# Splitting half of an output projection by heads, and moving its partial rows through a scratch tensor

**Trace summary.** One profiled execution on the slowest core, in us unless ns is written; L12 is line 12 of the kernel. 1 busy time (PEld: TensorE's weight loads), 2 busy tenths in 40 slices (PEclk: granted clock), 3 DMA queues, 4 the chain that ended last, 5 costly groups with the idle time before them and its releaser, 6 DMA issues.

```text
span 2255.7 us, 37554 instructions; the slowest of 8 cores (2240.9 to 2255.7 us)
## 1 busy us (share of the span) xinstructions
PE 2002.6 (89%) x11773; PEld 920.2 (41%) x11960; DVE 1095.7 (49%) x1703; ACT 1109.7 (49%) x1340; POOL 820.0 (36%) x670
## 2 busy tenths in 40 slices
PE   6989999999887767887899999997888899999998
PEld 3444444444333323333344444443333344444443
DVE  5666666665546646666322221115577642222355
ACT  2499999999982147774211211125767531211100
POOL 3458665866623644420110002217442011000443
PEclk9999999999999989899999999999999999999999
DMA  8100000600112341244662214423023466221343
GB/s 237 32 1 11 11 11 2 104 10 20 48 38 85 112 141 47 90 108 131 130 104 38 38 19 102 141 94 122 29 92 105 152 128 105 38 38 19 131 161 129
DMA packets 51946, 177.95 MB, mean 79 GB/s; under 512 B 6704, under 2 KB 7088, under 8 KB 49584
## 3 DMA queue, kind: packets, MB, share of 16 engines
q1 hardware_dynamic: 36640, 124.15, 15.9%
q0 software_dynamic: 15120, 51.39, 13.9%
HBM read 184.95 MB, written 41.95 MB: 101 GB/s over the span
## 4 chain that ended last, share of the span: by engine, by line
PE 71%; DVE 8%; issue 8%; ACT 6%; DMA 3%; POOL 1%; SPq 1%; DVEq 0%; ACTq 0%; POOLq 0%
PE PS L1418 25%; PE PS L1433 13%; PE PS L1277 4%; ACT ARENA L1713 4%; PE PS L1218 3%; PE PS L1242 3%; PE PS L1168 3%; PE PS L1378 3%; PE PS L1169 2%; PE PS L1280 2%; PE PS L1374 2%; PE PS L1255 2%; PE PS L1384 2%; PE PS L1220 1%; DMA spill_x<-ARENA 1%
## 5 line engine op out<-in xcount | busy, mean ns | idle before, releaser
L1418 PE MATMUL PS<-ARENA 128*128 128x512 bf16 x2633 | 580.7, 380 | 6.0 <-DVE ARENA L1524 3.1
L1713 ACT ACTIVATE ARENA<-PS,gbias 128x1024 bf16<-128x1024 f32 x512 | 539.7, 1115 | 61.8 <-PE PS L1169 58.9
L1418 PEld LDWEIGHTS PS<-ARENA 128*128 128x128 bf16 x2688 | 263.0, 98 | 319.5 <-issue 5.8
L1786 ACT ACTIVATE ARENA<-PS,b_s 128x512 f32<-128x512 f32 x168 | 115.2, 687 | 463.9 <-PE PS L1418 463.9
L1524 DVE SCALAR_TENSOR_TENSOR ARENA<-PS,b_s,ARENA 128x512 bf16<-128x512 f32 x168 | 126.1, 751 | 426.6 <-ACT ARENA L1786 426.4
L1433 PE MATMUL PS<-ARENA 128*128 128x512 bf16 x1378 | 305.5, 380 | 5.8 <-DVE ARENA L1518 4.2
L1168 PE MATMUL PS<-ARENA 64*128 64x512 bf16 x512 | 192.0, 375 | 42.0 <-ACT ARENA L1713 37.8
L1433 PEld LDWEIGHTS PS<-ARENA 128*128 128x128 bf16 x1408 | 137.4, 98 | 168.8 <-issue 7.5
L1218 PE MATMUL PS<-ARENA 64*128 64x512 bf16 x512 | 193.0, 377 | 13.5 <-PE PS L1244 5.1
L1220 PE MATMUL PS<-ARENA 64*128 64x512 bf16 x512 | 195.4, 382 | 0.0
L1169 PE MATMUL PS<-ARENA 64*128 64x512 bf16 x512 | 194.4, 380 | 0.0
(11 more groups left out here) (141 smaller groups left out, 3122.5 us busy)
## 6 DMA issues: line engine op xcount, KB each, us to landing
ARENA<-spill_x SPq DMA_DIRECT2D x80, 512.0 KB, 4.1
spill_x<-ARENA SPq DMA_DIRECT2D x64, 512.0 KB, 2.7
ARENA<-l_w POOLq DMA_DIRECT2D x44, 512.0 KB, 6.2
ARENA<-x SPq DMA_DIRECT2D x32, 512.0 KB, 8.0
ARENA<-l_w POOLq DMA_DIRECT2D x44, 256.0 KB, 8.7
ARENA<-xpos SPq DMA_DIRECT2D x8, 1024.0 KB, 7.2
ARENA<-spill_x SPq DMA_DIRECT2D x32, 256.0 KB, 2.9
out<-ARENA SPq DMA_DIRECT2D x16, 512.0 KB, 2.7
```

The costliest lines, as they stand in the source:

```text
L1418: k = e.matmul(bank(2 * p + ag), m.W1[cc % 4][:, c * 256 + ag * 128:c * 256 + ag * 128 + 128], m.XW[b][:, c, :], start=c == 0, stop=c == 7)
L1713: e.activation(exps(u), bank(2 * (u % 2), 2), AF.Exp, bias=gbias[a % 2][:, b:b + 1], scale=GSCALE).then_inc(s.S_exp, 1)
```

**Starting point.**

| | us |
|---|---|
| median of 3 executions | 2257.12 (2254.44 to 2468.86) |
| the profiled execution | 2257.24 |
| its span on the slowest core, core 4 | 2255.7 |
| spans of all cores | 2240.9 to 2255.7 |
| TensorE busy | 2002.6 (89%) |
| VectorE busy | 1095.7 (49%) |
| ScalarE busy | 1109.7 (49%) |
| GpSimd busy | 820.0 (36%) |

**Task.**

```python
x = layernorm(x + attn(x))        # 16 heads of 64, T = 2048, rope, full softmax
x = layernorm(x + ffn(x))         # two layers, below

# attn: y = softmax(q k^T / 8) v, heads side by side; returns y @ wo_w + wo_b
# ffn, each of DEPTH = 2 layers (8 heads of 64, window 512):
h = shift_token(x)                # second half of the features one token later
q, k, v = split(h @ wqkv)         # l2norm, scales, rotary with xpos tables
x = x + local_attention(q, k, v) @ wo
h = layernorm(shift_token(x))
a, g = split(h @ w1 + b1)
x = x + (a * gelu(g)) @ w2 + b2
```

**Patch.** The 16 W jobs of rows 1024 to 2047 (tiles 8 to 15) are split by heads. The products with head pairs 0 to 3 become jobs U of 4 products; they are queued from 20 steps after the start of pair 4 on and run as links of the half-job chain during the attention. Their results are added to x in four buffers ZU and stored to a scratch tensor, spill_u. W of these tiles keeps the 4 products with head pairs 4 to 7, and its XR buffers are loaded from spill_u instead of x. The loads of the first four residual tiles into XR stand ahead of the stores of the last three U tiles in the DMA queue. The first half of WO is free after the W of tile 7, and TAB[1] is loaded there at that point, no longer behind the last W. The weights LQK load in pair 7, where they loaded in pair 4. K and Q of later windows may be chosen once tile 10 is normed (before: 15), the X transposes are queued 3 steps after the norm outside the paced part (before: 5 or 6), K of the pair after next is queued 8 steps ahead (before: 5), V is put ahead of K and Q from chunk 17 on, and the two small ScalarE operations of the softmax bias stand ahead of the step's exponential. The buffers P4 and P5 change place at pair 7, where they did so at pair 4.

```diff
@@ -159,7 +159,7 @@
-MM = {"V": 8, "K": 8, "Q": 8, "s": 1, "W": 8, "X": 8, "v": 8, "k": 8, "q": 8, "o": 4, "h": 8, "Y": 8}
+MM = {"V": 8, "K": 8, "Q": 8, "s": 1, "U": 4, "W": 8, "X": 8, "v": 8, "k": 8, "q": 8, "o": 4, "h": 8, "Y": 8}
 STEP, REACH = 1.07, 0.6
 TURNED = 5.5
@@ -175,6 +175,11 @@
     if w > 0:
         return LAYER_TILES
     return [LAYER_TILES[0], LAYER_TILES[1], LAYER_TILES[2][:1]]
+
+
+def length(job):
+
+    return 4 if job[0] == "W" and job[2] >= 8 else MM[job[0]]
 class Plan:
...
@@ -228,18 +233,18 @@
     def choose(self, now, paced):
         heads = [i for i, (ready, job) in enumerate(self.queue) if ready <= now
-                 and (job[0] not in "kq" or job[2] == 0 or 15 in self.normed)
+                 and (job[0] not in "kq" or job[2] == 0 or 10 in self.normed)
                  and (job[0] != "W" or job[2] < 4 or self.normed.get(job[2] - 4, now) + 4 <= now)]
         held = self.hold.get(self.half, 0) > now
         if not paced:
             if self.half is not None:
                 return ("two", None)
             return ("one", heads[0]) if heads else None
-        for kinds in ("sX",) if held else ("sX", "KQ", "VW"):
+        for kinds in ("sX",) if held else ("sX", "V", "KQ", "WU") if len(self.chunks) > 16 else ("sX", "KQ", "VWU"):
             i = next((i for i in heads if self.queue[i][1][0] in kinds), None)
             if i is not None and self.free(self.queue[i][1], now):
                 return ("one" if kinds == "sX" else "two", i)
-        if self.half is not None and not held and not any(job[0] in "KQVW" and ready <= now + 3 for ready, job in self.queue):
+        if self.half is not None and not held and not any(job[0] in "KQVWU" and ready <= now + 3 for ready, job in self.queue):
             return ("two", None)
         return None
@@ -299,9 +304,9 @@
                 if what[0] == "two":
                     if job is not None:
                         self.half_bank[job] = self.bank(job)
-                    self.open = ["two", self.half, job, 0, 8]
+                    self.open = ["two", self.half, job, 0, max(length(j) for j in (self.half, job) if j is not None)]
                 else:
-                    self.open = ["one", len(self.jobs), None, 0, MM[job[0]]]
+                    self.open = ["one", len(self.jobs), None, 0, length(job)]
                     self.banks.append(self.bank(job))
                     self.jobs.append(job)
             what, g, job, m0, end = self.open
...
@@ -343,7 +349,7 @@
                 s.ex.append(("L2", stage, t))
                 if stage == 0:
                     self.normed[t] = now
-                self.push(kind, l, t, 0, now + (2 if t >= 12 and kind == "h" else 6 if kind == "X" and t < 7 else 5 if kind == "X" else 3))
+                self.push(kind, l, t, 0, now + (2 if t >= 12 and kind == "h" else 6 if kind == "X" and paced else 3))
         if not paced or not self.queue and any(self.units[u][0] == 31 and self.units[u][3] for u in s.av):
             s.late = self.early_work(now, False)
         self.steps.append(s)
@@ -356,16 +362,17 @@
         return s
     def mm_left(self):
-        return (sum(2 if j[0] in "hX" else MM[j[0]] for _, j in self.queue)
+        return (sum(2 if j[0] in "hX" else length(j) for _, j in self.queue)
                 + (self.open[4] - self.open[3] if self.open else 0))
     def follow(self, job, now):
         kind, l, a, b = job
         if kind == "s" and b == 3:
+            end = max(now + 1, self.ends[a])
             self.later[now + 1].append(("G0", 0, a))
-            self.later[now + 3].append(("G1", 0, a))
-            self.later[now + 4].append(("G2", 0, a))
+            self.later[min(now + 4, end)].append(("G1", 0, a))
+            self.later[min(now + 4, end)].append(("G2", 0, a))
         elif kind == "W" and b == 1:
             self.later[now + 1].append(("L1", 0, a))
             self.later[now + 1].append(("LA", 0, a))
@@ -430,10 +437,15 @@
             if p < 4:
                 for t in range(max(5, 4 + 3 * p), 7 + 3 * p):
                     self.push("V", 0, t, 1)
+            if p == 4:
+                for t in range(8, NT):
+                    for h in range(2):
+                        self.push("U", 0, t, h, self.now() + 20)
+            self.ends[p + 1] = self.now() + 64
             if p + 2 < NP:
                 end = self.now() + 64
                 self.hold["K", 0, p + 2, 0] = end
-                self.push("K", 0, p + 2, 0, end - 5)
+                self.push("K", 0, p + 2, 0, end - 8)
             self.pairs([(p, j) for j in range(4)])
         for p, j in ((7, 0), (7, 1), (7, 2), (7, 3)):
             n = len(self.chunks)
...
@@ -717,6 +730,7 @@
         m.R = [at(195 + 2 * i, 512, F32) for i in range(2)]
         m.BV = at(199, D, F32)
+        m.ZU = [at(35 + 4 * i, D, F32) for i in range(4)]
         m.LQK = at(35, NF * D, BF16)
         m.LV = at(51, NF * 512, BF16)
         m.LO = at(59, 4 * D, BF16)
...
@@ -776,8 +792,8 @@
             if k < 3:
                 return m.P[k]
             if k == 4:
-                return P5[int(a >= 4)]
-            return P4[2 if kind == "l" else int(a >= 4)]
+                return P5[int(a == NP - 1)]
+            return P4[2 if kind == "l" else int(a == NP - 1)]
         def job_done(e, *job):
@@ -847,20 +863,35 @@
             for l in range(2):
                 e.dma_start(out=spill_x1[l][0:1, 512:1024], in_=dins["zrow"]).then_inc(s.D_z, 16)
-            e.wait_ge(s.T_av, 384)
-            e.dma_start(out=m.TAB[0], in_=dins["xpos"][0]).then_inc(s.D_tab0, 16)
-            job_done(e, "Q", 0, NP - 1, 3)
-            e.dma_start(out=m.BO, in_=dins["bo"]).then_inc(s.D_bo, 16)
-            e.wait_ge(s.P_rb, 112)
-            for t in range(4):
-                e.dma_start(out=m.XR[t], in_=X[t * 128:(t + 1) * 128, :]).then_inc(D_xr[t], 16)
+            e.wait_ge(s.T_av, 256)
+            for t in range(8, 12):
+                e.dma_start(out=m.ZU[t % 4], in_=X[t * 128:(t + 1) * 128, :]).then_inc(D_u[t % 4], 16)
+            for t in range(8, NT):
+                if t == 13:
+                    e.wait_ge(s.T_av, 384)
+                    e.dma_start(out=m.TAB[0], in_=dins["xpos"][0]).then_inc(s.D_tab0, 16)
+                    job_done(e, "Q", 0, NP - 1, 3)
+                    e.dma_start(out=m.BO, in_=dins["bo"]).then_inc(s.D_bo, 16)
+                    e.wait_ge(s.P_rb, 112)
+                    for i in range(4):
+                        e.dma_start(out=m.XR[i], in_=X[i * 128:(i + 1) * 128, :]).then_inc(D_xr[i], 16)
+                e.wait_ge(s.V_pj, evicted[INDEX[("U", 0, t, 1)]][1])
+                e.dma_start(out=spill_u[t * 128:(t + 1) * 128, :], in_=m.ZU[t % 4]).then_inc(D_us[t % 4], 16)
+                if t + 4 < NT:
+                    e.wait_ge(D_us[t % 4], 16)
+                    e.dma_start(out=m.ZU[t % 4], in_=X[(t + 4) * 128:(t + 5) * 128, :]).then_inc(D_u[t % 4], 16)
             for t in range(NT):
                 e.wait_ge(s.V_ln, ln_index(0, t) + 1)
                 e.dma_start(out=spill_x2[t * 128:(t + 1) * 128, :], in_=m.XR[t % 4]).then_inc(D_st[t % 4], 16)
                 if t + 4 < NT:
                     e.wait_ge(s.P_xb, t + 1)
                     e.wait_ge(D_st[t % 4], 16 * (t // 4 + 1))
-                    e.dma_start(out=m.XR[t % 4], in_=X[(t + 4) * 128:(t + 5) * 128, :]).then_inc(D_xr[t % 4], 16)
+                    e.dma_start(out=m.XR[t % 4], in_=(X if t + 4 < 8 else spill_u)[(t + 4) * 128:(t + 5) * 128, :]).then_inc(D_xr[t % 4], 16)
+                if t == 7:
+                    for i in range(4):
+                        e.wait_ge(D_us[i], 32)
+                    job_done(e, "W", 0, 7, 1)
+                    e.dma_start(out=m.TAB[1], in_=dins["xpos"][1]).then_inc(D_tab[1], 16)
             for l in range(2):
                 sync_layer(e, l)
             for i in range(4):
@@ -874,7 +905,7 @@
                 e.wait_ge(s.P_xr, 16)
             else:
                 after_w2(e, 0)
-            for w in (1, 2):
+            for w in (2,) if l == 0 else (1, 2):
                 e.dma_start(out=m.TAB[w], in_=dins["xpos"][w]).then_inc(D_tab[w], 16)
             if l == 0:
@@ -959,12 +990,16 @@
                     kind, l, a, b = CHUNKS[n]
                     if kind == "g" and b == 0 and i == 3:
                         gpsimd_weights(e, a)
-                    if kind == "g" and a == NP - 1 and b == 0 and i == 6:
+                    if kind == "g" and a == NP - 1 and b == 1 and i == 3:
+                        for t in range(4):
+                            e.wait_ge(D_us[t], 32)
+                        e.dma_start(out=m.LQK, in_=dins["l0_wqk"]).then_inc(s.D_lw, 16)
+                    if kind == "g" and a == NP - 1 and b == 0 and i == 11:
                         for t in range(4):
                             e.wait_ge(s.D_bo, 16)
                             e.wait_ge(D_xr[t], 16)
```

(49 more changed lines are left out.)

**Effect.** About level: a run takes 0.49% less time than it did.

| | before | after |
|---|---|---|
| median time, us | 2257.12 | 2243.96 |
| range of the five runs, us | 2254.44 to 2468.86 | 2243.24 to 2244.61 |
| profiled execution / its span, us | 2257.24 / 2255.7 | 2243.24 / 2241.7 |
| ratio of the undisturbed runs | | 0.9951 (0.994 to 0.9962) |

The change is 0.5% faster: 13 us by the medians, 11 by the ratio.

A forecast was written before the change was run, and what follows sets the result against it. It took the attention as bound by ScalarE's exponentials, TensorE hardly behind, and no engine as full after it. 2257 - 10 (stretch after the attention) - 14 (table stall) + 4 (attention) = 2237 us, 2222 to 2254 in 8 of 10 cases.

The forecast's parts named there:

- the stretch after the attention: From the attention's end up to 800 us: 64 products leave, the stretch shrinks only in part, 10 us gained.
- the table loaded early: At 810 to 830 us: with the table loaded after the W of tile 7, most of a stall goes, 14 us gained.
- 15 to 27 us of TensorE work leave: After the attention: taking 64 products out removes 15 to 27 us of TensorE work, by full-clock and low-clock prices.
- no engine is full: After the attention, up to 800 us: W jobs, norms and first window's products wait in turn; TensorE 14.76 of 20 us.
- The price of the products: Seven products take 1.69 us at full clock; the 64 returning in the attention are about 15 us of TensorE work.
- the term named: In the attention: the 64 products return as half-jobs, with 16 more VectorE additions; 4 us lost.
- The forecast's other side: Attention exponentials delayed in full (15 us), both gains shrink to some 5 us: about 2267 us; no separate chance given.

**Why the time was in the range, and where the sum was wrong.**

The prediction was 2237 us (2222 to 2254), within 2%; the time is 2243.96. It was a sum of three terms: 10 us gained in the stretch after the attention by the 64 products that leave it, 14 us gained by the table loaded early, and 4 us lost in the attention to the same products. The main causes of the measured 13 us are these, in us at the median core: the order of the row tiles' transposes (the stretch between the last exponential and the last W addition is 14.6 shorter), the early table (11.5 gained at the start of the feed-forward part), and an attention that takes 10.7 longer.

**The stretch after the attention: size near, reason wrong.** The step that failed is "15 to 27 us of TensorE work leave", taken as what shortens the stretch. It did shrink, from 94.4 to 79.8 us. But with the W products of the upper eight tiles issued twice, which puts back as many products as the split removed, it took 80.4 us and the kernel 2244.06. And with no product split at all, the kernel before with its transposes queued 3 steps after the norm instead of 5 or 6 took 77.5 us for the stretch and 2246.5 us in all, ratio to before 0.9958 (0.9939 to 0.9976). The pace was set by a chain in the plan: a tile is normed only after the transposes of the tile two back, and the tile four further on uses its buffer only after its norm. So an earlier transpose lets every later tile come earlier. In the kernel before, tile 8 was ready for its transposes at 750.1 us, when its bf16 copy had been made, and they ran at 757.8. With that one number changed in it the copy was made at 738.1 and they ran at 738.2; in the whole change it was made at 747.7 and they ran at 748.8. The changed kernel with the later transposes put back was not measured: that the order is the cause there too is inferred from these two runs together. The prediction saw that "no engine is full" there, TensorE at 14.76 and VectorE at 12.83 of 20 us, and still priced the gain in TensorE time. Such a row says that an order or a latency binds, and the diff held an order that changed. The price of the products was a little high as well: 0.24 us each came from seven recorded in 1.69 us, and in the kernel after eight take 1.73, 0.22 each, so 64 are 14 us and not 15.

**The table: the mechanism right, the size near.** The forecast charged 14 us to a wait for a table that is loaded behind the last W. That wait, 18.8 us of GpSimd and 15.7 us of TensorE, vanished. With the load put back behind the last W they waited 14.6 and 8.7 us again, the feed-forward part started 11.5 us later (some 2 of these arose in the attention, where nothing of the plan differs), and the kernel took 2255.16 us, ratio to before 0.9998 (0.9988 to 1.0008). What was not seen is that the wait has a second cure: with only the transposes moved, the last W came 16 us earlier and other jobs lay behind it, and nothing waited for the table although it was loaded in its old place.

**The attention: the term named was fair, another was missing.** The sum charged 4 us for the split products. With them left out of the computation the last exponential started 5.3 us earlier and the kernel took 2236.17 us, 8 less, of which 2.7 had arisen by the start of the feed-forward part (what moves the later part, 1209 to 1217 us long under one plan, is not known). But the attention grew by 10.7, and 5.4 of that stays without them. Part of it is an edit that looked like a rewrite: a loop condition that had been evaluated again after each pop was evaluated once. It moves a product with the values one step later, into a step in which TensorE already has three products of a job. With that line put back, three pairs that have no split work went from 75.3, 75.3 and 75.4 us back to 74.6, 74.5 and 74.5, and the last exponential came 2.7 us earlier. The effect was in plain sight in ScalarE's timeline: two exponentials in a row that had waited 0.50 and 0.18 us for their scores waited 0.73 and 0.51. The other 2.7 us or so were not separated; they lie in pairs 4 to 7. The split itself costs unevenly: the jobs placed in pairs 4 and 5 were free within 0.1 us a pair, since gaps were there, while the six that ended in pair 7's first 12 steps made that pair 6.3 us longer (5 to 8, as the same plan of that pair took 87.5 to 89.8 us in three kernels).

**The sum.** 10.7 instead of 4 lost in the attention, 14.6 instead of 10 gained behind it, and the early table worth 11.5 instead of 14. Together they make 15.4 us; the feed-forward part starts 16.2 us earlier (1037.0 to 1020.8), and 13 us reached the end of the slowest core, against 20 forecast. The forecast fell in its range partly because the errors have opposite signs.

**The forecast's other side**, 2267 us, needed the added products to delay the exponentials in full (15 us) and both gains to shrink to some 5 us. The delay by the split was 5.3 us, and the two gains were 14.6 and 11.5.

So the split by heads, the large part of the diff, has little of the gain. It costs 5.3 us in the attention, it frees half of WO for the early table, and what it takes off TensorE later is hardly felt. A single changed number in the old kernel gives a ratio that can't be told from that of the whole, though the whole starts its feed-forward part 6 us earlier in the profiles (1020.8 against 1027.0).

**What to carry to other kernels.**

Where a row shows every engine at two thirds, don't price a change by the work that it removes: look for the chain of orders and buffers, and for the edit that touches it; doubling the removed work in the new kernel shows in one run whether it mattered. Try the one-number edits of a large diff alone in the old kernel before the large part is credited. And read a rewritten loop condition as a change of behaviour: comparing the start times of one repeated instruction, unit by unit, found here a shift of 0.8 us in 75 that the kernel's whole time couldn't show.

**What was not expected of the hardware.**

In the stretch after the attention the granted TensorE clock depends on how much is asked of TensorE, so that extra products are partly paid back. The clock has two levels, 1.2 and 2.4 GHz, and the shares here are means over both. From 705 to 784 us seven of the eight cores show a mean granted clock of 0.89 with the change, and one 0.91. With 64 more products in the same stretch and the same order they show 0.96 to 0.98. The number of products alone doesn't set it: in the kernel before, which has these 64 products too but takes 94 us for the stretch, the cores show 0.88 to 0.92 (696 to 784 us). A product of W took 0.22 us in one place (eight in 1.73 us, in the kernel after) and 0.43 in another (eight in 3.41 us, in the one before). So products added to a stretch with gaps cost less than their number says: 64 at 0.22 us are 14 us, TensorE's busy time rose by about 9, and the last W addition moved by about one. The Trainium skill, "TensorE: Matmul & The Clock Gate", Part 1, says that "the default state is throttled, and activity releases the throttle"; the traces agree, 0.89 against 0.96 to 0.98.
